# Where the expert stage of an attention and mixture-of-experts kernel loads and normalises its head sums

## The chip, the cores and the metric

The kernel runs on one core of one Trainium2 chip. The metric is the device time of one execution in microseconds. Three executions of the kernel before gave 1279.37, 1279.58 and 1282.88 us, median 1279.58 us.

## The reference, cut to what matters

For 2048 tokens of 512 features the reference computes a causal attention with 16 heads and linear position biases, and a mixture of 32 experts of which each token takes 8, and multiplies the two:

```
xn = layernorm(x)
s  = attention(xn)                 # softmax(q k^T * scale + bias) v, then @ out_w.T + out_b
h  = silu(xn @ w_gate[e]) * (xn @ w_up[e])
f  = sum over the 8 chosen experts e of  (h @ w_down[e]) * weight[token, e]
out = x + s * silu(f)
```

The attention's softmax is not divided by its sum head by head. The kernel keeps, for each head, 32 rows of unnormalised sums and one row of denominators; the division is made later, on tiles of all heads together.

## The kernel before, in words

There are three stages. The first turns and projects the inputs and makes the list of blocks: the 2048 x 8 pairs of token and expert are sorted by expert into 160 blocks of 128 rows (`NB`), an expert having four or five of them. The second is the attention, 32 passes of a head and a batch; beside it the expert weights are split into two float16 parts and written to a table in DRAM (`w_tab`, `w_parts` in the trace). The third, the expert stage, is what the change touches. It begins near 557 us of the span.

In the expert stage block `b` is gathered by POOL (`gather`, L1651) from `x_tab` into one of four buffers, turned by TensorE (`turn_block`, L843), copied by ScalarE (`take_block`, L1076), multiplied by gate and up weights (`gate_up`, L657), made a hidden value by ScalarE and VectorE (L1081, L1426, L1429, L1086, L1434), turned again (L862), multiplied by the down weights (`down`, L657, L875, L876), weighted by VectorE (`weigh`, L1448) and added by POOL's DMA into one of two sums in DRAM (`store`, L1660). PE's order in one step is: turn block b+3, gate and up of block b+2, turn the hidden value of b+1, down of b. POOL's order in one step is gather(b+7), then store(b). gather(b) waits until block b-4 is turned. store(b) waits until the scatter of block b-2 has landed, weigh(b) until that of block b-4 has landed. These DMAs are on the queue named q0.

SP issues all other DMAs, on the queue named q1, in the order written. At the stage's start it waits for the stores of the last head sums (L571), loads the denominators into `rden` (8 DMAs, L574), loads the sums of the heads into `o_T` (16 DMAs of 256 KB, L576), waits for their reciprocals (L577), stores these to `rden_dram` (8 DMAs, L579), waits until they have landed (L580), and loads them, each row repeated over the 32 rows of its head, into `rb` (4 DMAs of 1024 KB, L583). `rden` and `rb` are parts of the trace's `v_sb`, `o_T` of its `o_all`. Then come the expert weights. Three experts lie in three slots (`wslot`, `xT_all` in the trace) when the stage begins. `load_slot(g, s)` (L590 to L597) loads expert 3g + s into slot s by two DMAs (768 KB at L523, 512 KB at L524); it waits until the load before it has landed (L592, shown under L593) and until all blocks of the slot's former expert are done (`y_full`, L595, shown under L596). So expert 3 may be loaded when expert 0 is done, and expert 4 when expert 1 is done. `gate_up` and `down` wait for the weights of their expert. After the last expert SP waits for the sixteenth `ot_lo` and loads x again into `o_all` (L605, L607).

VectorE begins the stage with the wait for the denominators and their reciprocal (L1473, L1474) and then takes the first hidden values. After its first four blocks it waits for `o_T` and `rb` (L1481, L1482) and multiplies tile 0 of 16 of `o_T` by `rb` (`normalise_output`, L1463). Every eight blocks comes the next tile. ScalarE makes the high float16 half of a tile (`output_hi`, L1108), and VectorE its low half (`output_lo`, L1470), into `oT`, which lies over `rb`. PE uses `oT` only after the last block, in the output projection.

Of the kernel before, what the change touches and what calls it, by code (L numbers as in the profile page):

```python
# [21 lines left out]
def attention_times_moe_kernel(nc, x, qkv_w, qkv_b, out_w, out_b, slopes, router_w, w_gate, w_up, w_down, out):  # L22
    B, S, D = x.shape
    H = slopes.shape[0]
    HD = D // H
    E, _, I = w_gate.shape
    P = 128
    T = B * S
    NT = T // P
    C = D // P  # L30
# [13 lines left out]
    NB = T * K // P + E  # L44
    assert NB % 4 == 0 and NB * 3 <= 512
    NW = C * 2 * 2 * I + 4 * D
    WSLOTS = 3
# [15 lines left out]
    o_dram = nc.dram_tensor("o_sums", [H, HD + 1, T], F32, kind="Internal").ap()  # L63
    rden_dram = nc.dram_tensor("o_rdens", [H, T], F32, kind="Internal").ap()
# [8 lines left out]
    with ExitStack() as ctx:  # L73
# [190 lines left out]
        NR = H * T // P  # L264
# [132 lines left out]
        VAL_DONE = 9 + NT + 6  # L397
        NPROJ = 8 * TG
        HEADS = B * H
        PAIR = [(hh, b) for hh in range(2) for b in range(B)]  # L400
        NL = len(PAIR)
        AUG = 3 * HD
# [4 lines left out]
        def _(sp):  # L407
# [164 lines left out]

            for a in range(P // H):
                sp.dma_start(rden[a * H:(a + 1) * H, :], o_dram[:, HD, a * NR:(a + 1) * NR]).then_inc(den_ld, 16)  # L574
            for h in range(H):
                sp.dma_start(o_T[h * HD % P:h * HD % P + HD, h * HD // P, :], o_dram[h, 0:HD, :]).then_inc(ot_ld, 16)  # L576
            sp.wait_ge(rden_ok, 1)  # L577
            for a in range(P // H):
                sp.dma_start(rden_dram[:, a * NR:(a + 1) * NR], rden[a * H:(a + 1) * H, :]).then_inc(rden_st, 16)  # L579
            sp.wait_ge(rden_st, 16 * (P // H))  # L580
            for k in range(P // HD):
                rows = rden_dram.rearrange("(c q) t -> q c t", c=C)[k:k + 1, :, :].broadcast_to([HD, C, T])
                sp.dma_start(rb[k * HD:(k + 1) * HD, :, :], rows).then_inc(rb_ld, 16)  # L583

            sp.wait_ge(o_out, HEADS + 1)
            for i in range(2):
                sp.wait_ge(w_st[i], (E - WSLOTS + 1 - i) // 2 * 16)
# [2 lines left out]
            def load_slot(g, s):  # L590
                e = g * WSLOTS + s
                sp.wait_ge(wd_ld, g * (16 * WSLOTS) + 16 * s)  # L592
                sp.sem_inc(sp_seen, 1)  # L593
                free_at = sp.value_load(slot_wait[0:1, bass.ds(e, 1)], min_val=1, max_val=NB + 2)
                sp.wait_ge(y_full, free_at)  # L595
                sp.sem_inc(sp_seen, 1)  # L596
                load_expert(s, bass.ds(e, 1))  # L597

            with sp.Fori(0, E // WSLOTS - 1) as g:
                for s in range(WSLOTS):  # L600
                    load_slot(g + 1, s)
            for s in range(E % WSLOTS):
                load_slot(E // WSLOTS, s)

# [318 lines left out]
        def _(act):  # L923
# [165 lines left out]
            def step(b, s, blocks, hiddens):  # L1089
                if blocks:  # L1090
                    take_block(b + 3, 1 - s)
                if hiddens:
                    tanh_gate(b + 2, s)
                    hidden_hi(b + 2, s)
# [10 lines left out]
            def output_hi(t):  # L1105
# [2 lines left out]
                act.activation(oT[:, :, bass.ds(t, 1), 0, :].rearrange("p c t q -> p c (t q)"),  # L1108
                               o_T[:, :, bass.ds(t * P, P)], ACT.Copy, scale=SX).then_inc(ot_hi, 1)

            with act.Fori(0, NT) as g:
                for i in range(8):
                    step(g * 8 + i, i % 2, True, True)
                output_hi(g)
            with act.Fori(0, NB // 2 - 2 - NT * 4) as g:
                for s in range(2):
                    step(g * 2 + (NT * 8 + s), s, True, True)
            for b in range(NB - 4, NB):
                step(b, b % 2, b + 3 < NB, b + 2 < NB)

# [9 lines left out]
        def _(dve):  # L1130
# [306 lines left out]
            def take_hidden(b, s):  # L1437
                dve.wait_ge(t2, b + 3)
                dve.wait_ge(y_full, b + 1)
                dve.tensor_copy(hT[s].rearrange("p m q -> p (m q)"), bank[:, 6 + s, :].bitcast(F16)[:, 0:3 * P])\  # L1440
                    .then_inc(ht_ok, 1)
# [9 lines left out]
            def four_blocks(g, first=False, tail=False):  # L1451
                for q in range(4):
                    b, s = g * 4 + q, q % 2
                    if not (tail and q >= 2):
                        hidden(b + 2, s)
                    if not (tail and q == 3):
                        take_hidden(b + 1, 1 - s)
                    if not (tail and q >= 2):
                        hidden_lo(b + 2, s)
                    weigh(g, q, first)  # L1460
# [9 lines left out]
                dve.scalar_tensor_tensor(out=halves[:, :, 1, :], in0=o_T[:, :, bass.ds(t * P, P)], scalar=SX,  # L1470
                                         in1=halves[:, :, 0, :], op0=ALU.mult, op1=ALU.subtract).then_inc(ot_lo, 1)

            dve.wait_ge(den_ld, 16 * (P // H))  # L1473
            dve.reciprocal(rden, rden).then_inc(rden_ok, 1)  # L1474
            hidden(0, 0)
            hidden_lo(0, 0)
            hidden(1, 1)
            hidden_lo(1, 1)
            take_hidden(0, 0)
            four_blocks(0, first=True)  # L1480
            dve.wait_ge(ot_ld, 16 * H)  # L1481
            dve.wait_ge(rb_ld, 16 * (P // HD))  # L1482
            normalise_output(0)
            with dve.Fori(0, NT - 1) as g:
                four_blocks(g * 2 + 1)
                four_blocks(g * 2 + 2)
                normalise_output(g + 1)
                output_lo(g)
            with dve.Fori(0, 2) as g:
                four_blocks(g + (2 * NT - 1))  # L1490
            output_lo(NT - 1)
            with dve.Fori(0, NB // 4 - 2 - 2 * NT) as g:
                four_blocks(g + (2 * NT + 1))
            four_blocks(NB // 4 - 1, tail=True)

            def add_bias(t):
# [209 lines left out]
```

## Time and profile before

| what | value |
|---|---|
| median of three executions | 1279.58 us |
| the profiled execution's own time | 1279.87 us |
| its span | 1278.1 us |
| PE busy | 1160.2 us, 91% |
| DVE busy | 824.3 us, 64% |
| POOL busy | 812.3 us, 64% |
| q1 (SP's queue) | 191.35 MB, 46.2% of 16 engines' span |
| q0 (POOL's queue) | 84.05 MB, 33.1% |

The span is cut into 40 slices of about 32 us. A digit is a busy share in tenths. The DMA row is the mean busy share of 16 DMA engines, and GB/s what they moved. A queue's share is the time that its packets took, as a share of 16 engines over the stretch; a queue's share times the stretch is called its engine time in what follows.

### The profile page before, as it was taken

Reading aid. Unit: us, or ns where it says so; the run is one execution under the profiler, and the core shown is the slowest. Engines: PE = TensorE matmul, PEld = TensorE weight load, DVE = VectorE, ACT = ScalarE, POOL = GpSimd, SP = SyncE. Lnnn points to the kernel's source line nnn. Section 1 sums busy time; section 2 is a strip of 40 time slices with the busy share of each in tenths; the row PEclk is TensorE's granted clock in tenths of the full one; section 3 lists DMA queues with packets and bytes.
Section 4 is the critical chain, followed back from the end, with each engine's and each line's share of the span. In section 5 each row is a group of like instructions: output and inputs, shape, how many; then the busy total and the mean of one; then the engine's idle time right before and its main releaser. Section 6 shows DMA issues by size and latency. Waiting matters only on the chain.

```text
span 1278.1 us, 31331 instructions
## 1 busy us (share of the span) xinstructions
PE 1160.2 (91%) x8902; PEld 643.9 (50%) x8903; DVE 824.3 (64%) x2088; ACT 692.0 (54%) x1240; POOL 812.3 (64%) x688
## 2 busy tenths in 40 slices
PE   4898999999999999975599999999999999999993
PEld 3454334544444444443355555555555555565541
DVE  5527947888888888832355555555655555555569
ACT  3654306888888888852244444444544444444311
POOL 5643755887778887343366666666767666666552
PEclk9998999999999999988699999999999999999997
DMA  8338405898898898859789999888988889898675
GB/s 315 133 114 298 136 26 178 282 282 277 276 282 269 275 281 285 272 152 229 165 207 223 217 225 216 217 217 205 210 220 207 221 200 218 194 246 145 99 225 193
DMA packets 129930, 275.89 MB, mean 216 GB/s; under 512 B 20064, under 2 KB 46048, under 8 KB 128864
## 3 DMA queue, kind: packets, MB, share of 16 engines
q1 hardware_dynamic: 89952, 191.35, 46.2%
q0 software_dynamic: 39936, 84.05, 33.1%
q8 instruction: 18, 0.29, 0.1%
q14 instruction: 24, 0.20, 0.1%
HBM read 164.74 MB, written 110.40 MB: 215 GB/s over the span
## 4 chain that ended last, share of the span: by engine, by line
PE 58%; DVE 17%; issue 10%; DMA 7%; SPq 3%; ACT 3%; DVEq 1%; POOL 1%; ACTq 0%; POOLq 0%
PE bank L657 37%; PE bank L843 6%; DVE scratch L1345 5%; PE bank L728 4%; DVE xT_all L1372 3%; PE bank L876 3%; PE bank L875 3%; PE bank L862 2%; DMA v_sb<-o_rdens 2%; DMA xT_all<-w_parts 2%; PE bank L770 2%; DVE scratch L1512 1%; DMA o_rdens<-v_sb 1%; ACT scratch L1023 1%; DVE o_all L1503 1%
## 5 line engine op out<-in xcount | busy, mean ns | idle before, releaser
L657 PE MATMUL bank<-xT_all,scratch 128*128 x2400 | 473.8, 340 | 2.7 <-issue 0.4
L1660 POOL DMA_INDIRECT y_sum<-scratch,row_idx x160 | 257.1, 1607 | 187.2 <-DVE scratch L1448 98.3
L657 PEld LDWEIGHTS bank<-xT_all,scratch 128*128 128x128 f16 x2400 | 224.4, 98 | 132.8 <-issue 12.6
L1345 DVE CUSTOM_DVE_ANT_0 scratch<-bank,scratch 128x1024 f32<-128x1024 f32 (+7 forms) x256 | 190.7, 754 | 36.9 <-PE bank L728 31.3
L1023 ACT ACTIVATE scratch<-bank,k_bias 128x1024 f32<-128x1024 f32 (+7 forms) x256 | 185.4, 737 | 47.8 <-PE bank L770 18.7
L1651 POOL DMA_INDIRECT scratch<-x_parts,tok_idx x160 | 161.9, 1012 | 58.2 <-issue 32.2
L1426 DVE SCALAR_TENSOR_TENSOR scratch<-scratch,bank 128x192 f32<-128x192 f32 x160 | 56.5, 353 | 214.2 <-ACT scratch L1081 211.1
L1076 ACT ACTIVATE scratch<-bank 128x1024 f16<-128x1024 f16 x160 | 163.3, 1021 | 45.0 <-PE bank L843 36.4
L770 PE MATMUL bank<-scratch 128*64 128x128 f32 (+3 forms) x960 | 177.5, 426 | 5.7 <-ACT scratch L1023 3.1
L1611 POOL DMA_INDIRECT slot_list<-o_all x128 | 134.7, 1052 | 35.0 <-issue 34.9
L1086 ACT ACTIVATE scratch<-scratch 128x128 f16<-128x128 f32 x160 | 49.5, 309 | 164.2 <-DVE scratch L1429 164.2
L1081 ACT ACTIVATE scratch<-bank 128x192 f32<-128x192 f32 x160 | 52.8, 330 | 149.2 <-PE bank L657 149.2
L1448 DVE TENSOR_SCALAR scratch<-bank,slot_w 128x512 f32<-128x512 f32 x160 | 118.9, 743 | 1.5 <-PE bank L876 1.5
L843 PEld LDWEIGHTS bank<-identh,scratch 128*128 128x128 f16 x1280 | 80.4, 99 | 61.0 <-issue 39.1
L843 PE MATMUL bank<-identh,scratch 128*128 128x128 f16 x1280 | 100.0, 222 | 5.9 <-DVE scratch L1379 1.3
L657 PE MATMUL bank<-xT_all,wT 128*128 128x512 f16 x384 | 93.4, 399 | 1.6 <-issue 0.8
L1631 POOL TENSOR_TENSOR xT_all<-wT,xT_all 128x512 f16<-128x512 f32 x64 | 90.2, 1430 | 0.0
L1628 POOL CAST xT_all<-wT 128x512 f16<-128x512 f32 x64 | 38.8, 632 | 77.9 <-ACT wT L1018 77.9
L862 PE MATMUL bank<-identh,scratch 128*128 128x128 f16 x480 | 53.1, 219 | 32.2 <-DVE scratch L1435 31.0
L770 PEld LDWEIGHTS bank<-scratch 128*64 128x64 f32 x960 | 63.8, 136 | 34.3 <-ACT scratch L1023 17.8
L1372 DVE SCALAR_TENSOR_TENSOR xT_all<-wT,xT_all 128x768 f16<-128x768 f32 x64 | 73.6, 1153 | 4.0 <-ACT xT_all L1011 4.0
L1434 DVE TENSOR_TENSOR scratch<-scratch 128x128 f16<-128x128 f32 x160 | 47.6, 298 | 44.0 <-ACT scratch L1087 43.7
(166 smaller groups left out, 1725.0 us busy)
## 6 DMA issues: line engine op xcount, KB each, us to landing
w_parts<-xT_all SPq DMA_DIRECT2D x29, 768.0 KB
xT_all<-w_parts SPq DMA_DIRECT2D x29, 768.0 KB
w_parts<-xT_all SPq DMA_DIRECT2D x29, 512.0 KB, 5.8
xT_all<-w_parts SPq DMA_DIRECT2D x29, 512.0 KB, 8.1
wT<-in_L_ffn_w_gate_dram SPq DMA_DIRECT2D x32, 384.0 KB, 4.9
wT<-in_L_ffn_w_up_dram SPq DMA_DIRECT2D x32, 384.0 KB, 5.6
y_sum<-scratch SPq DMA_DIRECT2D x4, 2176.0 KB, 8.8
o_all<-_attn_hidden_states_dram SPq DMA_DIRECT2D x8, 1024.0 KB, 10.2
```

Source lines behind the costliest of these rows:

```text
L657: ins = pe.matmul(o, aT(i), b(j), start=first and k == 0, stop=last and k == 2, **kw)
L770: ins = pe.matmul(bank[VW * odd:VW * (odd + 1), 6 + l % 2, i // 2 * P:512], v_cur[l % 2][:, j, :], p_[:, i - j:QT - j:2, :], start=(j == 0 ...
L843: ins = pe.transpose(t[:, c, :], xg[q][:, c * P:(c + 1) * P], identh[:, :])
L1023: act.activation(pr[j % 2][:, 0:S - j * P], bank[:, 2 + 2 * (j % 2):4 + 2 * (j % 2), :].rearrange("p a k -> p (a k)")[:, 0:S - j * P], ACT ...
L1076: act.activation(xb[s].rearrange("p c q -> p (c q)"), bank[:, s, :].bitcast(F16), ACT.Copy).then_inc(xb_ok, 1)
L1345: dve.tensor_tensor_reduce(tb[:, at_:at_ + keys], s_[:, 0:keys], alibi[hh][:, S - keys:S], -1.0 / SS, 3.0e38, ALU.add, ALU.min, mn[:, i:i ...
L1372: ins = dve.scalar_tensor_tensor(out=to, in0=raw, scalar=SW, in1=h, op0=ALU.mult, op1=ALU.subtract)
L1448: dve.tensor_scalar(ysb[q], bank[:, 4 + q % 2, :], slot_w[:, bass.ds(g * 4 + q, 1)], None, ALU.mult)\
L1611: pool.indirect_dma_start(slots, bass.IndirectOffsetOnAxis(ap=place[:, c:c + 1].bitcast(U32), axis=0), payload[:, c, :], None).then_inc(li ...
L1631: ins = pool.tensor_tensor(slot_d[to][:, k, 1, :], raw, slot_d[to][:, k, 0, :], ALU.subtract)
L1651: pool.indirect_dma_start(xg[q], None, x_tab, bass.IndirectOffsetOnAxis(ap=tok_idx[:, b:b + 1].bitcast(U32), axis=0))\
L1660: pool.indirect_dma_start(y_sum[b % 2], bass.IndirectOffsetOnAxis(ap=row_idx[:, b:b + 1].bitcast(U32), axis=0), ysb[b % 4], None, compute_ ...
```

## The change

Block counts: `NBLK` is 2 x 2048 / 128 = 32.

- VectorE takes the reciprocal of the denominators after the hidden values of blocks 0 and 1 and the first `take_hidden`. It waits for `o_T` and `rb` after 32 blocks where it was 4, and makes a tile every four blocks where it was eight. The last low half is made after 96 blocks.
- ScalarE follows: it runs 32 blocks without a tile, then four blocks and a tile, 16 times.
- SP issues the load of expert 3 first, `load_slot(1, 0)`, which waits for expert 0's last block. Behind it come the stores of the reciprocals, the loads of `o_T`, the wait for the stores, the loads of `rb`, and then the load of expert 4 and the others.

```diff
@@ sync
             for a in range(P // H):
                 sp.dma_start(rden[a * H:(a + 1) * H, :], o_dram[:, HD, a * NR:(a + 1) * NR]).then_inc(den_ld, 16)
-            for h in range(H):
-                sp.dma_start(o_T[h * HD % P:h * HD % P + HD, h * HD // P, :], o_dram[h, 0:HD, :]).then_inc(ot_ld, 16)
-            sp.wait_ge(rden_ok, 1)
-            for a in range(P // H):
-                sp.dma_start(rden_dram[:, a * NR:(a + 1) * NR], rden[a * H:(a + 1) * H, :]).then_inc(rden_st, 16)
-            sp.wait_ge(rden_st, 16 * (P // H))
-            for k in range(P // HD):
-                rows = rden_dram.rearrange("(c q) t -> q c t", c=C)[k:k + 1, :, :].broadcast_to([HD, C, T])
-                sp.dma_start(rb[k * HD:(k + 1) * HD, :, :], rows).then_inc(rb_ld, 16)
-
             sp.wait_ge(o_out, HEADS + 1)
...
-            with sp.Fori(0, E // WSLOTS - 1) as g:
+            load_slot(1, 0)
+            sp.wait_ge(rden_ok, 1)
+            for a in range(P // H):
+                sp.dma_start(rden_dram[:, a * NR:(a + 1) * NR], rden[a * H:(a + 1) * H, :]).then_inc(rden_st, 16)
+            for h in range(H):
+                sp.dma_start(o_T[h * HD % P:h * HD % P + HD, h * HD // P, :], o_dram[h, 0:HD, :]).then_inc(ot_ld, 16)
+            sp.wait_ge(rden_st, 16 * (P // H))
+            for k in range(P // HD):
+                rows = rden_dram.rearrange("(c q) t -> q c t", c=C)[k:k + 1, :, :].broadcast_to([HD, C, T])
+                sp.dma_start(rb[k * HD:(k + 1) * HD, :, :], rows).then_inc(rb_ld, 16)
+            for s in range(1, WSLOTS):
+                load_slot(1, s)
+            with sp.Fori(0, E // WSLOTS - 2) as g:
                 for s in range(WSLOTS):
-                    load_slot(g + 1, s)
+                    load_slot(g + 2, s)
@@ scalar
+            with act.Fori(0, NBLK // 2) as g:
+                for s in range(2):
+                    step(g * 2 + s, s, True, True)
             with act.Fori(0, NT) as g:
-                for i in range(8):
-                    step(g * 8 + i, i % 2, True, True)
+                for i in range(4):
+                    step(g * 4 + (NBLK + i), i % 2, True, True)
                 output_hi(g)
@@ vector
-            dve.wait_ge(den_ld, 16 * (P // H))
-            dve.reciprocal(rden, rden).then_inc(rden_ok, 1)
             hidden(0, 0)
             hidden_lo(0, 0)
             hidden(1, 1)
             hidden_lo(1, 1)
             take_hidden(0, 0)
+            dve.wait_ge(den_ld, 16 * (P // H))
+            dve.reciprocal(rden, rden).then_inc(rden_ok, 1)
             four_blocks(0, first=True)
+            with dve.Fori(0, NBLK // 4 - 1) as g:
+                four_blocks(g + 1)
             dve.wait_ge(ot_ld, 16 * H)
             dve.wait_ge(rb_ld, 16 * (P // HD))
             normalise_output(0)
             with dve.Fori(0, NT - 1) as g:
-                four_blocks(g * 2 + 1)
-                four_blocks(g * 2 + 2)
+                four_blocks(g + NBLK // 4)
                 normalise_output(g + 1)
                 output_lo(g)
-            with dve.Fori(0, 2) as g:
-                four_blocks(g + (2 * NT - 1))
+            with dve.Fori(0, 1) as g:
+                four_blocks(g + (NBLK // 4 + NT - 1))
             output_lo(NT - 1)
```

## Rows read from the trace of the kernel before

**Rows 1.** The page's 40 slices: tenths busy, granted clock, DMA share.
```profile
PE   4898999999999999975599999999999999999993
PEclk9998999999999999988699999999999999999997
DMA  8338405898898898859789999888988889898675
```

**Rows 2.** Waits between 557 and 700 us: us in total, times, longest.
```profile
PE bank L862 <- DVE scratch L1435: 30.1, 2, 26.7
DVE o_all L1463 <- DMA v_sb<-o_rdens: 29.0, 1, 29.0
POOL y_sum L1660 <- DMA y_sum<-scratch,row_idx: 11.6, 4, 5.4
DVE v_sb L1474 <- DMA v_sb<-o_sums: 9.6, 1, 9.6
```

**Rows 3.** Timeline: start, us, instruction [idle before <- releaser]; the last is block 3.
```profile
564.83 0.33 ACT L1081 ACTIVATE scratch<-bank 128x192 f32<-128x192 f32 x1 [3.36 <-PE bank L657]
567.27 1.75 DVE L1474 RECIPROCAL v_sb<-v_sb 128x256 f32<-128x256 f32 x1 [9.59 <-DMA v_sb<-o_sums]
570.64 0.34 PE L862 MATMUL bank<-identh,scratch 128*128 128x128 f16 x3 [3.33 <-DVE scratch L1435]
...
588.93 0.74 DVE L1448 TENSOR_SCALAR scratch<-bank,slot_w 128x512 f32<-128x512 f32 x1
```

**Rows 4.** VectorE's weighting of blocks 15 and 18, same columns.
```profile
663.97 0.74 DVE L1448 TENSOR_SCALAR scratch<-bank,slot_w 128x512 f32<-128x512 f32 x1
...
675.49 0.74 DVE L1448 TENSOR_SCALAR scratch<-bank,slot_w 128x512 f32<-128x512 f32 x1
```

**Rows 5.** SP's queue of DMA issues, same columns; the last two are experts 3 and 4.
```profile
566.05 7.46 SPq L576 DMA_DIRECT2D o_all<-o_sums  x16
...
592.37 2.21 SPq L583 DMA_DIRECT2D v_sb<-o_rdens  x4
...
596.75 0.37 SPq L524 DMA_DIRECT2D xT_all<-w_parts  x1
...
636.38 0.33 SPq L523 DMA_DIRECT2D xT_all<-w_parts  x1
```

**Rows 6.** DMA queues between 566 and 592 us: packets, MB, share.
```profile
q1 hardware_dynamic: 1090, 4.36, 72.5%
```

**Rows 7.** DMA queues between 592 and 621 us.
```profile
q1 hardware_dynamic: 865, 5.51, 75.1%
```

**Rows 8.** DMA queues between 574 and 580 us.
```profile
q1 hardware_dynamic: 236, 1.29, 101.0%
q0 software_dynamic: 2, 0.01, 0.6%
```

**Rows 9.** DMA queues between 598 and 616 us.
```profile
q1 hardware_dynamic: 466, 3.34, 82.2%
q0 software_dynamic: 309, 0.79, 21.5%
```

**Rows 10.** DMA queues between 636 and 646 us, a weight load among blocks.
```profile
q0 software_dynamic: 501, 1.15, 59.3%
q1 hardware_dynamic: 288, 1.31, 36.4%
```

**Rows 11.** DMA queues between 640 and 700 us, the steady stage.
```profile
q0 software_dynamic: 3501, 8.25, 66.4%
q1 hardware_dynamic: 1058, 4.67, 24.0%
```

**Rows 12.** A group of lines between 557 and 1206 us: busy us, mean ns.
```profile
L1470 DVE SCALAR_TENSOR_TENSOR v_sb<-o_all,v_sb (+1 forms) x16 | 10.9, 682 | 0.0
```

**Rows 13.** A window: busy PE, PEld, DVE, ACT, POOL; clock, DMA share, GB/s.
```profile
664.00:900.00 236.00, 233.29 (x1717) 139.37 (x1716) 136.60 (x384) 114.18 (x253) 160.62 (x123) 1.00 0.89 215
```

**Rows 14.** SP's wait for the sixteenth tile, and x loaded after it.
```profile
SPq L607 <- DVE v_sb L1470: 20.3, 1, 20.3
```

More of the change, by code:

```diff
@@ L399, in attention_times_moe_kernel @@
         HEADS = B * H
+        NBLK = 2 * T // P
         PAIR = [(hh, b) for hh in range(2) for b in range(B)]
@@ L1109, in output_hi @@
                                o_T[:, :, bass.ds(t * P, P)], ACT.Copy, scale=SX).then_inc(ot_hi, 1)
+            with act.Fori(0, NBLK // 2) as g:
+                for s in range(2):
+                    step(g * 2 + s, s, True, True)
             with act.Fori(0, NT) as g:
-                for i in range(8):
-                    step(g * 8 + i, i % 2, True, True)
+                for i in range(4):
+                    step(g * 4 + (NBLK + i), i % 2, True, True)
                 output_hi(g)
-            with act.Fori(0, NB // 2 - 2 - NT * 4) as g:
+            with act.Fori(0, (NB - 4 - NBLK) // 2 - NT * 2) as g:
                 for s in range(2):
-                    step(g * 2 + (NT * 8 + s), s, True, True)
+                    step(g * 2 + (NBLK + NT * 4 + s), s, True, True)
             for b in range(NB - 4, NB):
@@ L1484, in _ @@
             with dve.Fori(0, NT - 1) as g:
-                four_blocks(g * 2 + 1)
-                four_blocks(g * 2 + 2)
+                four_blocks(g + NBLK // 4)
                 normalise_output(g + 1)
                 output_lo(g)
-            with dve.Fori(0, 2) as g:
-                four_blocks(g + (2 * NT - 1))
+            with dve.Fori(0, 1) as g:
+                four_blocks(g + (NBLK // 4 + NT - 1))
             output_lo(NT - 1)
-            with dve.Fori(0, NB // 4 - 2 - 2 * NT) as g:
-                four_blocks(g + (2 * NT + 1))
+            with dve.Fori(0, NB // 4 - 1 - NBLK // 4 - NT) as g:
+                four_blocks(g + (NBLK // 4 + NT))
             four_blocks(NB // 4 - 1, tail=True)
```

## The prediction

> **What bounds the kernel now.** I read the page's slices first [rows 1]. TensorE stands at 9 tenths nearly everywhere. The exception in the middle, 7, 5, 5, 9 in PE's digits, is the start of the expert stage, near 557 to 640 us, and PE's clock falls there too. Then I read the waits of that stretch [rows 2]. VectorE waits 9.6 us for the denominators and 29.0 us for `rb`, and PE waits 30.1 us in all for a hidden value, 26.7 of them at once. The timeline [rows 3] shows the first one cost PE 3.33 us: ScalarE's tanh began at 564.83 and ended 0.33 later, and VectorE could have gone on then, but did its reciprocal until 569.0. Outside this stretch the stage is held by PE: 233.3 us busy in 236 at full clock [rows 13]. The step of a block there is (675.49 - 663.97) / 3 = 3.84 us [rows 4]. So what can be had is PE's two gaps and the slow clock behind them.
>
> The resource to watch is the DMA engines. In the steady stage they are busy to 0.89 [rows 13], and the DMA row of the page has 8 and 9 from there on [rows 1]. The loads of 2 x 4.19 MB (`o_T` and `rb`) are moved by the change into a stage that has a tenth of its DMA time free.
>
> **What each transfer costs in engine time.** A gather and a scatter are 0.262 MB each (128 rows of 2 KB). q0 took 66.4% of 60 us for 8.25 MB [rows 11]: 39.8 us, 4.83 us per MB, 2.53 us for the pair of one block. q1 took 24.0% of 60 us for 4.67 MB of weights, 3.08 us per MB, 4.0 us for an expert's 1.31 MB. From 566 to 592, `o_T` and the reciprocals took 72.5% of 26 us = 18.9 us [rows 6]. From 592 to 621, `rb` and expert 3 took 75.1% of 29 us = 21.8 us [rows 7], so `rb` takes 17.8 us. In the steady stage a step of 3.84 us needs 2.53 for its pair and, at some 4.7 blocks per expert, 0.86 for weights: 3.39, a share of 0.88, which agrees with the 0.89 of the window.
>
> **The change, part by part.**
> The reciprocal behind `take_hidden(0, 0)`: the denominators had landed by 567.27 [rows 3]; VectorE now comes to the wait near 569, so it waits for nothing. Behind it in the queue is `hidden(2)`, whose product PE makes later than that, so 1.75 us of reciprocal lie under gate and up of block 2. Gain 3.3 us of PE. If the denominators were late, VectorE and, one step on, PE would stand for just that time; bounds 0 and the old 9.6, I take 0.
>
> The wait for `rb` behind 32 blocks: the 26.7 us of PE go, if nothing else is late. In the old order block 3 was weighted at 588.93 [rows 3]; now at 585.6. Block 18 would follow at 585.6 + 15 x 3.84 = 643.2, against 675.49 [rows 4]: 32.3 us is the most that can be had, the slow clock behind the stall included.
>
> Tiles every four blocks: 16 instructions each on ScalarE and twice VectorE, as before, 682 ns each on VectorE [rows 12]. VectorE and ScalarE have over a third of the steady stage idle (136.6 and 114.2 us busy in 236, [rows 13]). None is added, so 0. If the cover is gone, each tile costs at most 0.68 + 0.68 us, but that holds for the old order too.
>
> SP: load of expert 3. It waits for expert 0's blocks. Expert 0 and 1 together have nine, since expert 4 was asked for at 636.38 [rows 5], right after block 8. The reference's router gives the first expert 509 tokens, four blocks. So it is issued at 585 us (588.5 had it five). Queue q1, which moved `o_T` from 566 to 590, now lies idle until 585. That is what the new order gives away. Behind it SP issues the stores, 16 loads (7.46 us of issuing, [rows 5]), and the four of `rb` when the stores have landed, near 597. Then it waits for block 8 and issues expert 4, behind everything else on q1.
>
> When is block 18, the first of expert 4, weighted? Engine time from 585: expert 3, 4.0; `o_T` with the reciprocals, 18.9; `rb`, 17.8; expert 4, 4.0; together 44.7 us. q0 must have moved the scatters of blocks 4 to 14 and the gathers of 12 to 21 (up to block 11 they are issued), 21 transfers = 10.5 pairs, 26.6 us. The sum is 71.3 us at a share of 1.0, so 656 us; with 2 to 3 us until the last gather is turned, multiplied and weighted, 659. At PE's own pace 643 would do, so DMA binds. Gain 675.5 - 659 = 16.5 us.
>
> Second way, by what q0 gets. While q1 has its large loads in line, q0 got 0.79 MB in 18 us [rows 9], 44 GB/s, and from 574 to 580 next to nothing [rows 8], though a gather had been issued. In old order this hurt little, since the first blocks had been gathered ahead and nothing followed. Expert 3's load takes 8 us and PE reaches block 5 at 593. `o_T` and `rb` take 36.7 / 0.822 = 44.6 us, until 638. q0 moves 1.97 MB in it, 3.75 pairs, which brings the landed scatters to block 8 and, with four buffers, the weighting to 12. Expert 4's load with 115 GB/s for q0 [rows 10] brings 1.5 pairs by 646, expert 5's, issued at 647, as much by 655. That is block 15 at 655. The remaining three at 3.5 us, midway between 2.53 us for a pair alone and the 4.56 us of a pair at 115 GB/s, give 665.5. Gain 10 us.
>
> After block 18 POOL has no lead left. A pair takes 4.56 us beside a weight load (0.524 MB at 115 GB/s), 0.7 more than PE's step, for two blocks: 1.4 us for each load until the lead is back, I take two loads, 3 us. The first way then gives 13.6 us, the second 10. I take 12. SP's late wait for the sixteenth tile, 20.3 us [rows 14], goes, and x is loaded right behind the last weights; PE isn't waiting there, so 0 of either sign.
>
> Sum: 1279.87 (the profiled execution) - 12 = 1267.9. That execution was 0.3 above the median of 1279.58, so 1267.6; I say **1267.5 us**.
>
> **Rivals.**
> *A, the forecast, DMA gives back some two thirds.* 1261 to 1274.
>
> *B, no new wait.* All of 32.3 us: 1279.6 - 32.3 = 1247.3. For it: from 566 to 592 PE ran its first five blocks at full step beside q1's loads. Against it: 71.3 us of engine time would have to pass in 58. The Trainium skill, "DMA: Bandwidth & Descriptors", section "Bandwidth", gives 341 GB/s for a 1 MB transfer and 425 for 16 MB; by it the two loads would take some 20 to 25 us, an estimate from that page, and B would hold. This trace disagrees: 1.29 MB in 6 us at 101% share is 215 GB/s [rows 8].
>
> *C, the stall only moves.* q0 is shut out wholly while `o_T` and `rb` move. PE stops when its four buffers are used, near block 8 at 604, until 593 + 37 = 630, and ten pairs at 4.56 us then bring block 18 to 675.6, which is where it was. 1279.6, within 4. For it: the 0.01 MB of [rows 8]. Against: the 0.79 MB of [rows 9]. The Trainium skill's page "DMA: Bandwidth & Descriptors", section "Queues, rings and completion order", says that a DMA engine takes turns between queues by whole packets, several descriptors to a turn; by it the queue with the larger rows has the larger share, q0 is slowed but not shut out, and the result is A's and not C's. The 3.34 to 0.79 MB of [rows 9] agrees.
>
> *D, slower: expert 4's weights.* They are last in q1 behind 9.8 MB. PE needs them right after block 15. If q1, sharing with q0, moves 11.1 MB at the 131 GB/s of [rows 10], they land at 585 + 85 = 670. Block 18 comes 11.5 us after block 15's place [rows 4], at 681.5: 6 us later than before, 1285.6. It decides when they land after 664, below 11.1 / 79 = 141 GB/s. Against it: q1 kept 3.34 MB in 18 us, 186 GB/s, with q0 at its side [rows 9].
>
> *E, slower: the lead never comes back.* Each of 27 later weight loads costs 1.4 us more: 1267.5 + 35 = 1302. Against it: before, POOL waited on scatters only 11.6 us in all up to 700 [rows 2], and caught up between loads.
>
> **How the numbers follow.** 0.3% is 3.8 us, about what a measurement of this kernel can tell from no change. A has 0.59, B 0.09, C 0.19, D 0.10, E 0.03. Faster by over 0.3% is below 1275.7: B and nearly all of A, 0.67. Within: C and a few of A, 0.20. Slower: D and E, 0.13. For the range I go down to 1252, on the way to B (its clean case is left out), and up to 1283, which takes C whole and leaves D and E.
>
> **What would show it.** The 26.7 us wait at L862 and the 29.0 us wait at L1463 gone. Expert 3's load issued near 585, `rb` near 597, expert 4 in line behind it. From 593 to 655 blocks at 5 to 11 us each, with POOL's stores waiting for scatters and VectorE for them. Block 18 weighted between 655 and 666, and 3.84 us a step after 680. Wrong would be: block 18 near 643 (B) or at 675 and later (C, D), PE waiting for `w_parts` (D), or a step of 4 us and more after 700 (E).

## The result and the profile after

The changed kernel took 1272.49 us (median of 8, 1263.99 to 1276.28), the kernel before 1279.41 us beside it (median of 8, 1274.27 to 1282.88). The ratio is 0.9939, with an interval of 0.9909 to 0.9968: some 4 to 12 us faster. In a later comparison on another occasion it was 0.9965 (0.9946 to 0.9983), 2 to 7 us. The profiled execution took 1272.72 us, with a span of 1270.9.

The slices of the changed kernel's page, to be laid beside [rows 1]:

```profile
PE   4898999999999999989699999999999999999993
PEclk9998999999999999999899999999999999999997
DMA  8339415989898898848998989898999989987675
```

The hole in the middle, 7, 5, 5 in PE's digits, has become 8, 9, 6 in the same three slices. In slices this wide the clock's dip is nearly gone; it has moved to shorter stops, as the windows further down show. The DMA digit 4 in the middle is q1 standing idle before expert 3's load.

The waits of the changed kernel between 557 and 700 us answer to [rows 2]. Lines have shifted: L848 turns a gathered block (843 before), L1669 is the store (1660).

```profile
POOL y_sum L1669 <- DMA y_sum<-scratch,row_idx: 44.1, 13, 6.2
PE bank L848 <- DMA scratch<-x_parts,tok_idx: 17.0, 7, 5.7
```

Both waits for the denominators and for `rb` are gone. In their place POOL waits for its own scatters, 44.1 us in 13 waits, where it had 11.6; while it stands at a store it issues no gather, and so PE waits for gathers, seven times, 5.7 us at most. That is one long stall turned into several short ones, and 16.2 of PE's 17.0 us of waiting lie before 645 us. The stops also cost clock: between 624 and 632 us PE's granted clock was 0.57, near the lower of its two levels, 1.2 of 2.4 GHz (the columns are those of [rows 13]):

```profile
624.00:632.00 8.00, 4.38 (x20) 2.53 (x21) 0.47 (x1) 1.02 (x1) 2.38 (x2) 0.57 1.04 246
```

SP's queue in the changed kernel, to [rows 5]; the load at 602.62 is expert 4's, the one at 645.08 expert 5's:

```profile
582.99 0.35 SPq L525 DMA_DIRECT2D xT_all<-w_parts  x1
...
588.05 7.78 SPq L597 DMA_DIRECT2D o_all<-o_sums  x16
595.87 1.84 SPq L601 DMA_DIRECT2D v_sb<-o_rdens  x4
602.62 0.36 SPq L525 DMA_DIRECT2D xT_all<-w_parts  x1
...
645.08 0.33 SPq L525 DMA_DIRECT2D xT_all<-w_parts  x1
```

SP's wait before that last load is for expert 4's landing, and it is long (in total, times, longest):

```profile
SPq L585 <- DMA xT_all<-w_parts: 64.0, 4, 40.9
```

The two queues while the large loads move, 598 to 640 us of the changed kernel:

```profile
q1 hardware_dynamic: 1215, 7.69, 70.9%
q0 software_dynamic: 1211, 2.86, 33.8%
```

Their shares make 104.7%: the engines are full. q0 gets 2.86 MB in 42 us, 68 GB/s; PE's own step would want 0.524 MB in 3.84 us, 136 GB/s.

VectorE's weighting of blocks 3, 15 and 18, to [rows 3, 4]:

```profile
583.68 0.74 DVE L1456 TENSOR_SCALAR scratch<-bank,slot_w 128x512 f32<-128x512 f32 x1
...
650.21 0.74 DVE L1456 TENSOR_SCALAR scratch<-bank,slot_w 128x512 f32<-128x512 f32 x1
...
662.64 0.74 DVE L1456 TENSOR_SCALAR scratch<-bank,slot_w 128x512 f32<-128x512 f32 x1
```

Laid side by side, all blocks' weightings give this table (us of the span, one profiled execution each, read from such rows):

| block | 3 | 8 | 13 | 18 | 32 | 80 | 152 | last |
|---|---|---|---|---|---|---|---|---|
| before | 588.9 | 636.9 | 655.8 | 675.5 | 729.1 | 913.8 | 1191.9 | 1213.2 |
| changed | 583.7 | 603.4 | 641.1 | 662.6 | 716.5 | 906.5 | 1183.7 | 1205.0 |
| gain | 5.2 | 33.5 | 14.7 | 12.9 | 12.6 | 7.3 | 8.2 | 8.2 |

By block 8 all of the old stall is won. By block 18 it is down to 12.9, and another 5.3 us go between blocks 32 and 80. In a second trace of the changed kernel ("The changed kernel again", below) the gain was 14.9 us at block 18, 11.4 at block 80 and 11.0 at the last block.

The window that answers to [rows 13] shows PE 228.99 us busy where it was 233.29, since it takes in the late gathers after 700 us:

```profile
664.00:900.00 236.00, 228.99 (x1688) 137.77 (x1686) 138.29 (x384) 113.41 (x252) 155.70 (x121) 0.99 0.90 212
```

### The profile page after: what moved, and what is told of

Same layout as the page of the kernel before. It is cut to its first block, busy times and chain, and to the rows that moved or that the text cites. A ratio compares the mean times of both kernels' runs of the same rounds, so it can differ in the third digit from the quotient of the medians.

```text
span 1270.9 us, 31430 instructions
## 1 busy us (share of the span) xinstructions
PE 1158.2 (91%) x8902; PEld 643.7 (51%) x8903; DVE 825.1 (65%) x2088; ACT 692.9 (55%) x1240; POOL 811.4 (64%) x688
## 4 chain that ended last, share of the span: by engine, by line
PE 53%; DVE 19%; issue 13%; DMA 7%; POOL 4%; ACT 3%; DVEq 1%; SPq 0%; POOLq 0%; ACTq 0%
PE bank L662 34%; DVE scratch L1353 5%; PE bank L848 5%; DMA scratch<-x_parts,tok_idx 5%; PE bank L733 4%; DVE xT_all L1380 3%; PE bank L881 2%; PE bank L880 2%; POOL y_sum L1669 2%; PE bank L867 2%; PE bank L775 2%; POOL scratch L1660 1%; DVE scratch L1521 1%; DVE scratch L1526 1%; DVE o_all L1512 1%
## 5 line engine op out<-in xcount | busy, mean ns | idle before, releaser
L1669 POOL DMA_INDIRECT y_sum<-scratch,row_idx x160 | 254.9, 1593 | 185.9 <-DMA y_sum<-scratch,row_idx 104.4
L848 PE MATMUL bank<-identh,scratch 128*128 128x128 f16 x1280 | 98.9, 220 | 30.4 <-DMA scratch<-x_parts,tok_idx 23.8
L848 PEld LDWEIGHTS bank<-identh,scratch 128*128 128x128 f16 x1280 | 78.8, 98 | 86.9 <-issue 66.2
L1597 POOL TENSOR_TENSOR scratch<-scratch 128x512 f16<-128x512 f32 x32 | 49.2, 1544 | 38.0 <-ACT scratch L961 38.0
```

Of the source, the lines that this page charges most:

```text
L848: ins = pe.transpose(t[:, c, :], xg[q][:, c * P:(c + 1) * P], identh[:, :])
L1669: pool.indirect_dma_start(y_sum[b % 2], bass.IndirectOffsetOnAxis(ap=row_idx[:, b:b + 1].bitcast(U32), axis=0), ysb[b % 4], None, compute_ ...
```

## The experiments

Each kernel was timed beside the kernel before, and each ratio below is to the median of before on the same chip. There were three chips: 1276.48 us (the changed kernel again, the small loads, SP's old order, `rb` in quarters), 1277.68 us (the reciprocal alone, `o_T` early, the two with rows of 2 KB) and 1280.35 us (half removed, the two of "Finer still", the quiet stretch). Between chips, ratios are compared and not times. A block's place is read from one profiled execution of each kernel. The theory is that the loads of `o_T` and `rb` fill the DMA engines and so starve the gathers and scatters of q0. The rivals were the denser tiles and loops, the order of SP itself, PE's clock, and the late weights of expert 4.

### The changed kernel again

> The changed kernel itself, on the chip of the three others, as the thing they are compared with. Expected as recorded before: 5 to 9 us under the kernel before, with q1's loads of o_T and rb from 588 to 642 us of the span and block 18 weighted near 662.

Measured: 1272.73 us, 0.9965 (0.9946 to 0.9983). Block 18 at 660.6, last block at 1202.2. The span of the profiled execution was 1268.4. Less gained than in the first comparison; the intervals overlap. PE's waits for gathers up to 700 us were 15.0 us in all, so the picture is the same in both traces.

### The large loads nearly removed

```diff
-                sp.dma_start(o_T[h * HD % P:h * HD % P + HD, h * HD // P, :], o_dram[h, 0:HD, :]).then_inc(ot_ld, 16)
+                sp.dma_start(o_T[h * HD % P:h * HD % P + HD, h * HD // P, 0:P], o_dram[h, 0:HD, 0:P]).then_inc(ot_ld, 16)
...
-                rows = rden_dram.rearrange("(c q) t -> q c t", c=C)[k:k + 1, :, :].broadcast_to([HD, C, T])
-                sp.dma_start(rb[k * HD:(k + 1) * HD, :, :], rows).then_inc(rb_ld, 16)
+                rows = rden_dram.rearrange("(c q) t -> q c t", c=C)[k:k + 1, :, :].broadcast_to([HD, C, T])[:, :, T - P:T]
+                sp.dma_start(rb[k * HD:(k + 1) * HD, :, T - P:T], rows).then_inc(rb_ld, 16)
...
-                dve.tensor_tensor(o_T[:, :, bass.ds(t * P, P)], o_T[:, :, bass.ds(t * P, P)], rb[:, :, bass.ds(t * P, P)],
+                dve.tensor_tensor(o_T[:, :, bass.ds(t * P, P)], o_T[:, :, 0:P], rb[:, :, T - P:T],
```

> The changed kernel with the loads of o_T and rb cut to one tile of 16 each (0.26 MB for 4.19), every tile's product being made from that one tile; output hence not the reference's. Theory DMA (the loads share the engines with gathers and scatters and PE waits for gathers): the 20 us that the changed kernel still loses between block 8 and block 18 go, block 18 near 643, 24 to 27 us under the changed kernel's 1272, so near 1248. Rival tiles (the tile every four blocks and the extra loops cost what is missing): no more than 5 us under the changed kernel. Rival clock (PE slow for other reasons): the same.

Measured: 1246.84 us, 0.9761 (0.9740 to 0.9781), 26 us under the changed kernel. Block 18 was weighted at 641.66; the waits of this kernel between 557 and 700 us:

```profile
POOL y_sum L1669 <- DMA y_sum<-scratch,row_idx: 4.9, 5, 1.3
PE bank L848 <- DMA scratch<-x_parts,tok_idx: 0.8, 1, 0.8
```

All tiles, loops and copies are there as in the changed kernel, so the rival tiles falls, and so does a slow clock with a cause of its own: the granted clock was 1.00 from 600 to 664 us, where the changed kernel had 0.92. The step from block 32 to 152 is 3.856 us, and 3.857 in the kernel before. Between blocks 32 and 96 alone, where the tiles come every four blocks, it is 3.864 against 3.842: the denser tiles cost 1.4 us at most.

### Half of it removed

```diff
-                sp.dma_start(o_T[h * HD % P:h * HD % P + HD, h * HD // P, :], o_dram[h, 0:HD, :]).then_inc(ot_ld, 16)
+                sp.dma_start(o_T[h * HD % P:h * HD % P + HD, h * HD // P, 0:P], o_dram[h, 0:HD, 0:P]).then_inc(ot_ld, 16)
...
-                dve.tensor_tensor(o_T[:, :, bass.ds(t * P, P)], o_T[:, :, bass.ds(t * P, P)], rb[:, :, bass.ds(t * P, P)],
+                dve.tensor_tensor(o_T[:, :, bass.ds(t * P, P)], o_T[:, :, 0:P], rb[:, :, bass.ds(t * P, P)],
```

> The changed kernel with o_T's loads cut to one tile of 16 (every tile's product is made from it; output not the reference's), rb's loads whole. Theory DMA: the loss goes with the engine time of the large loads; half of it gone, PE's lead absorbs more than half of the rest: 1252 to 1260. Rival (rb's loads alone, the later half, make the loss): the same as the changed kernel within 3 us.

Measured: 1262.43 us, 0.9863 (0.9832 to 0.9893). Block 18 at 651.3. With 641.7 for none of the bytes (the run above) and 660.6 (662.6 in the first trace) for all, each of the two loads of 4.2 MB costs 9 to 11 us. It is linear within these numbers; I had expected the second half to be cheaper, and 1252 to 1260 us. In this order and with rows of 8 KB the price thus goes by the bytes. That it is the same in another order or with other rows does not follow, and the runs below show that it is not.

### The reciprocal alone

```diff
@@ of the kernel before, vector
-            dve.wait_ge(den_ld, 16 * (P // H))
-            dve.reciprocal(rden, rden).then_inc(rden_ok, 1)
             hidden(0, 0)
...
             take_hidden(0, 0)
+            dve.wait_ge(den_ld, 16 * (P // H))
+            dve.reciprocal(rden, rden).then_inc(rden_ok, 1)
             four_blocks(0, first=True)
```

> The kernel before with only the reciprocal moved behind the first take_hidden. Theory: PE's gap of 3.3 us goes and the clock is better in the first ten us, so PE's first blocks come 5 us earlier, but rb still ends when the loads are done; the reciprocal itself comes 1.4 us later, so the stores and rb come no earlier. Then VectorE's wait at the first tile takes the gain back: the same as before within 2 us. Rival: the gain stays, 3 to 5 us under the kernel before.

Measured: 1277.81 us, 0.9998 (0.9982 to 1.0014): no difference. The trace says why. VectorE's and PE's waits in this kernel between 557 and 700 us:

```profile
DVE o_all L1463 <- DMA v_sb<-o_rdens: 33.6, 1, 33.6
PE bank L862 <- DVE scratch L1435: 28.0, 1, 28.0
```

Block 3 came at 582.4, 6.5 us earlier, but `rb` landed when it landed, and the wait grew from the 29.0 of [rows 2] to 33.6.

### SP's old order under the new waits

```diff
+            for h in range(H):
+                sp.dma_start(o_T[h * HD % P:h * HD % P + HD, h * HD // P, :], o_dram[h, 0:HD, :]).then_inc(ot_ld, 16)
+            sp.wait_ge(rden_ok, 1)
...
+                sp.dma_start(rb[k * HD:(k + 1) * HD, :, :], rows).then_inc(rb_ld, 16)
             sp.wait_ge(o_out, HEADS + 1)
...
-            load_slot(1, 0)
-            sp.wait_ge(rden_ok, 1)
...
```

All lines between the first and the last come back to where the kernel before has them; expert 3 stands behind them.

> The changed kernel's VectorE and ScalarE (reciprocal later, first tile after 32 blocks, one every four), but SP's order of the kernel before: o_T, stores, rb, then expert 3. It asks what the new order of SP itself is worth. Theory DMA: the loads begin at 566 instead of 583, so 8 to 15 us under the changed kernel, unless expert 3, last in line, lands after block 13 is through; it would land near 623 to 630 and PE wants it at about 615, so part of that is given back: 2 to 10 us under. Rival (PE waits for expert 3 as for everything else in a full queue): 5 us or more above the changed kernel.

Measured: 1268.31 us, 0.9931 (0.9904 to 0.9959), against the changed kernel's 0.9965 in the same job. Block 18 at 656.4, 4 to 6 us earlier. PE waited for gathers 12.2 us in all up to 700 and not for a weight load. So in the whole change it is the late first wait that gains (with the reciprocal, which gains nothing alone), and the new order of SP seems to cost some 4 us. The two intervals overlap a little, so the 4 us rest on the places of block 18 as well.

### o_T early, rb behind expert 3

```diff
+            for h in range(H):
+                sp.dma_start(o_T[h * HD % P:h * HD % P + HD, h * HD // P, :], o_dram[h, 0:HD, :]).then_inc(ot_ld, 16)
+            sp.wait_ge(rden_ok, 1)
+            for a in range(P // H):
+                sp.dma_start(rden_dram[:, a * NR:(a + 1) * NR], rden[a * H:(a + 1) * H, :]).then_inc(rden_st, 16)
...
             load_slot(1, 0)
-            sp.wait_ge(rden_ok, 1)
...
             sp.wait_ge(rden_st, 16 * (P // H))
```

> The changed kernel with o_T alone put back to its early place, rb whole behind expert 3 as in the change. Theory DMA (q1 idle from 566 to 583 is what the new order gives away): 3 to 8 us under the changed kernel, block 18 near 655, between the old order's 656 and better. Rival (only what stands behind expert 3 counts): half of the changed kernel's loss goes, 10 us under.

Measured: 1264.85 us, 0.9899 (0.9877 to 0.9921), 8 us under the changed kernel's 0.9965. In time this lies at the edge of what was expected and does not rule out the rival's 10. Block 18 at 656.3 does: half of the loss gone would be 651, as in the run with half of the bytes. From 566 to 583 q1 now moved 3.42 MB, where the changed kernel moved 0.03. Its block 18 is that of the old order; the difference between the two in time, 0.9899 and 0.9931, is inside the intervals.

### rb in quarters

`load_rdens(k)` is the k-th of rb's four DMAs; o_T and the stores stand early, as in the run above.

```diff
...
+            load_slot(1, 0)
+            sp.wait_ge(rden_st, 16 * (P // H))
+            load_rdens(0)
+            load_slot(1, 1)
+            load_rdens(1)
+            load_slot(1, 2)
+            load_rdens(2)
+            load_slot(2, 0)
+            load_rdens(3)
...
```

> The changed kernel with o_T loaded at once behind the denominators (as before the change), and the four loads of rb one each behind the loads of experts 3, 4, 5 and 6. Theory DMA: q1 no longer idles from 566 to 583, and between the weights q0 gets its turn, so POOL's lead is not used up: block 18 at 645 to 652, 10 to 18 us under the changed kernel. Rival: if it is the sum of large rows ahead of PE in q1 that counts and not when they are moved, block 18 stays at 660 or later and the time within 3 us of the changed kernel.

Measured: 1265.47 us, 0.9919 (0.9893 to 0.9945). Block 18 at 657.8, not 645 to 652; the time is 6 us under the changed kernel by the ratios, not 10 to 18, and no better than with `o_T` early alone. A quarter (1 MB in rows of 8 KB) with the weights before it still holds q0 off for longer than POOL's lead: the step went to 8.9 us after block 10 and 9.2 after block 16. Moving the loads without making them gentler did little for block 18.

### The changed kernel with rows of 2 KB

```diff
-            for h in range(H):
-                sp.dma_start(o_T[h * HD % P:h * HD % P + HD, h * HD // P, :], o_dram[h, 0:HD, :]).then_inc(ot_ld, 16)
+            by_place = o_dram.rearrange("(c q) d t -> q d c t", c=C)
+            for j in range(T // 512):
+                for k in range(P // HD):
+                    sp.dma_start(o_T[k * HD:(k + 1) * HD, :, j * 512:(j + 1) * 512],
+                                 by_place[k, 0:HD, :, j * 512:(j + 1) * 512]).then_inc(ot_ld, 16)
...
```

`rb` is cut by columns in the same way, into 16 DMAs; `by_place` is `o_dram` seen as quarter, row, chunk and token.

> The changed kernel, its o_T and rb loads in the same place of SP's order and with the same bytes, but cut by columns so that every contiguous piece is 2 KB and not 8 KB (o_T 16 DMAs as before, rb 16 for 4). Theory rows: q0 is short because an engine that turns to q1 has large pieces to move; with pieces of q0's own size q0's share between 595 and 635 us rises from 57 to 79 GB/s to over 100, and the large loads cost less engine time per MB (x, loaded in 2 KB pieces, cost 2.9 us per MB, o_T 4.3): block 18 at 645 to 655, 7 to 15 us under the changed kernel. Rival bytes: only the bytes count; block 18 at 660 to 664, the time within 3 us of the changed kernel. Rival small pieces: more packets cost more; slower than the changed kernel.

Measured: 1268.33 us, 0.9925 (0.9904 to 0.9947). The time is 5 us under the changed kernel by the ratios, where 7 to 15 were expected. Block 13 came at 626.2, 15 us before the changed kernel's 641. But block 18 came at 664.0. The queues from 595 to 640 us, first of the changed kernel's second trace and then of this kernel (packets, MB, share):

```profile
q1 hardware_dynamic: 1380, 8.48, 69.7%
q0 software_dynamic: 1384, 3.23, 35.0%
```

```profile
q1 hardware_dynamic: 3999, 7.28, 65.9%
q0 software_dynamic: 1970, 4.60, 42.0%
```

PE's longest wait in this kernel, and SP's issues of `rb` and of expert 4:

```profile
PE bank L667 <- DMA xT_all<-w_parts: 14.3, 1, 14.3
```

```profile
601.62 27.50 SPq L606 DMA_DIRECT2D v_sb<-o_rdens  x16
629.91 1.86 SPq L525 DMA_DIRECT2D xT_all<-w_parts  x1
```

q0 moved 4.60 MB in these 45 us and 3.23 in the changed kernel. So the size of q1's pieces changes how the two queues share: q0's part of the bytes rose from 28% to 39%. PE ran on until block 15 and then stood 14.3 us for expert 4's weights, which came last in q1. This is rival D's place and its wait. There is a second reason why they may have been late: SP took 27.50 us to issue the 16 DMAs of `rb`, where it took 1.84 for four, and so issued expert 4 at 629.91 and not at 602.62. No run parts the late issue from the place behind everything else in q1. The engine time per MB of q1 was 0.659 x 45 / 7.28 = 4.1 us, and 0.697 x 45 / 8.48 = 3.7 in the changed kernel: small pieces are not cheaper in engine time, though I had expected that they would be.

### Quarters with rows of 2 KB

The edits of the last two together, with `o_T` early.

> The spread order of before (o_T at once, a quarter of rb behind each of experts 3 to 6) with 2 KB pieces. Theory rows: the steps of 6 to 9 us that each quarter of rb cost in 8 KB pieces shrink to 4 to 5; block 18 near 646, block 32 near 700, time 1248 to 1256. Rival bytes: as the spread order with 8 KB pieces, 1262 to 1268.

Measured: 1258.59 us, 0.9857 (0.9830 to 0.9884). Block 18 at 646.0, block 32 at 700.2. Both parts were needed: small pieces, so that q0 has its turn, and the weights ahead of them, so that nothing that PE wants stands behind. The time is a little above what was expected, since the step from block 32 to 152 is 3.918 us and not 3.857. The trace shows what holds it. These are waits between 900 and 1180 us, long after the last large load:

```profile
POOL y_sum L1682 <- DMA y_sum<-scratch,row_idx: 45.1, 19, 4.3
PE bank L861 <- DMA scratch<-x_parts,tok_idx: 6.4, 9, 1.6
```

The kernel before has 19.0 us in 12 waits for scatters there, and none of PE for a gather, at the same DMA share of 0.88. POOL had not got its lead back in this execution.

### Finer still

```diff
-        NBLK = 2 * T // P
+        NBLK = 5 * T // P
...
+            for n in range(16):
+                load_o(n)
+                load_rdens(n)
+                load_slot((4 + n) // WSLOTS, (4 + n) % WSLOTS)
```

`load_o(n)` and `load_rdens(n)` load 256 KB each in rows of 2 KB. The first of the two runs has no `load_o` in this loop: it loads `o_T` early. With `NBLK` at 80 the first tile comes after 80 blocks.

> o_T at once behind the denominators, rb in 16 pieces of 256 KB and 2 KB rows, one behind each weight load of experts 3 to 18; the first tile after 80 blocks. Theory DMA (what costs is a piece that keeps q0 out longer than POOL's lead): a piece of 1.2 us engine time with a weight load costs nothing visible; only o_T's 16 loads remain. Block 18 near 642 to 646, time 1250 to 1256, 3 to 8 us under the spread order with four quarters (1258.6). Rival lead (o_T alone uses up POOL's lead and it never comes back): the step stays near 3.91 us, 1256 to 1260.

> As e14, but o_T too is cut into 16 pieces, one with each of rb's: nothing large is in q1 before block 80. Each weight load then carries 0.52 MB more, engine share (2.53 x 4.7 + 4.0 + 1.5) / 18 = 0.97 up to block 80. Theory lead: POOL keeps its lead at the start and PE waits for no gather before the share nears 1; 1247 to 1253. Rival bytes: at 0.97 the gathers are late now and then, as many us as e14; 1252 to 1258.

Measured: 1260.32 us, 0.9855 (0.9825 to 0.9886), with `o_T` early, and 1257.91 us, 0.9832 (0.9801 to 0.9864), with both in pieces. Block 18 came at 645.3 and 642.8, so the second has all of the 32 us at that point. Both times lie above the ranges of the theories, the second within its rival's range and the first 0.3 us over it. In the first the step from block 32 to 152 was 3.920 us, as its rival said. The second lost later what it had won: block 80 stood at 891.7, where the kernel without the large loads had 881.7. Its windows, before and after the pieces end:

```profile
620.00:900.00 280.00, 264.03 (x1958) 158.56 (x1956) 144.79 (x420) 125.90 (x281) 178.32 (x139) 1.00 0.94 230
900.00:1180.00 280.00, 274.02 (x2026) 164.59 (x2024) 168.78 (x466) 137.62 (x305) 190.12 (x145) 1.00 0.89 203
```

From block 32 to 80 the step was 4.06 us, (891.7 - 697.0) / 48. The bytes still have a price, but a smaller one. At block 80 this kernel is 10.0 us behind the one without the large loads, the kernel with quarters in rows of 2 KB 6.5 us, and the changed kernel 21 to 25. At the last block the changed kernel is 23 to 25 us behind, and these two and the quarters in rows of 2 KB 12 to 14. These three are the fastest versions with the reference's whole work; their intervals don't part them.

### A quiet stretch

```diff
+            for s in range(WSLOTS):
+                load_slot(3, s, 8)
```

`load_slot(3, s, 8)` loads an eighth of the columns of experts 9 to 11.

> The changed kernel, but the weights of experts 9, 10 and 11 are loaded to one eighth only (the rest of a slot keeps an older expert's values; output not the reference's), so that q1 is nearly quiet for some 13 blocks near block 35. Theory lead (POOL fell behind between blocks 8 and 18 and never catches up, which is why the changed kernel's step later is 3.89 us and not 3.86): POOL catches up in the quiet stretch, waits for VectorE again afterwards, and the step from block 56 on is 3.86: 3 to 5 us under the changed kernel. Rival (something else of the change sets the step, as the denser tiles or the loops): the step stays 3.89, at most 1 us under it.

Measured: 1269.43 us, 0.9919 (0.9891 to 0.9948), 6 us under the changed kernel's 0.9965 and 3 under its 0.9939; some of this can be the bytes left out. The step was 3.866 us from block 32 to 56 and 3.844 from 104 to 152, but 3.923 between. The changed kernel's second trace had 3.890, 3.892 and 3.855 without the quiet stretch, and POOL had caught up in it by itself. So there was no lost lead for the quiet stretch to give back, and the run can't test the theory. It does show one thing against it: from block 56 to 104 POOL was ahead (its waits at a store were 26.3 us for VectorE and 9.6 for a scatter), PE waited for no gather, and the step was still 3.923 and not 3.86. What makes these 0.06 us a block is open.

## Why the prediction was right, and where it was off

The forecast was 1267.5 us, in a range of 1252 to 1283. Measured were 1272.49, a gain of 7 us in the medians where 12 were forecast, and some 4 us in the second comparison. So the time, the sign and the mechanism came as forecast, and the gain was a third to two thirds of its size.

**The waits that go.** Shown. PE's first gap and its slow clock gave 5.2 us by block 3, where I had 3.3: the clock of the first blocks was the part I left out. From 565 to 575 us the granted clock was 0.84 before and 1.00 after. It was also 0.57 and 0.79 from 557 to 565, before the gap, and with a single trace of the kernel before nothing shows that this part is the change's. The reciprocal found its data there: it began at 568.68 without a wait. It is worth nothing by itself, as the run with it alone shows.

**What is late next.** Shown, and in the place forecast: not the tiles, not VectorE, but q0. With the loads cut the kernel came to 1246.84; rival B's 1247.3 was the price of a change whose loads cost nothing. Block 18 was forecast at 659 by engine time and at 665.5 by q0's share, and came at 662.6 and 660.6. The sum of engine times, with shares of before, was thus good to 4 us, but that is in part luck. It let DMA bind up to block 18. In the trace DMA let go near block 14, at 646.6 us, and the four blocks after it came at 3.6 to 4.6 us each. It had no term for the slow clock between the stops. The kernel without the large loads had block 14 at 626.2 and block 18 at 641.7, so the whole loss of some 20 us was there by block 14. The second way had q0's rate too low, 44 GB/s for 68. It put block 12 at 638 and block 18 another 27.5 us on; measured were 634.4 and 28.2 us. At 68 GB/s its own count would have reached block 14 by 638, so it had started the count too far on, and the two errors nearly cancelled.

**Rival C**, a stall merely moved, falls: q0 was slowed, not shut out. **Rival D** did not occur: expert 4, issued at 603, kept SP waiting for 40.9 us and had landed by 645, and PE was through with block 15 only at 650. It was 5 us away; in the run with rows of 2 KB, where q0 was served better and PE came sooner, it came.

**The term that was mis-sized** is the one for the time after block 18. I gave two weight loads, 3 us, until POOL's lead was back. In the first trace it was not back for some 60 blocks: between block 32 and 80 the changed kernel lost another 5.3 us (12.6 to 7.3), at 3.96 us a step. This was no even loss. Block 45 alone came 7.6 us after block 44: PE waited for one gather and then ran some 3 us at the lower level of its clock (granted 0.50 from 766 to 768 us).

```profile
764.95 0.92 PE L848 MATMUL bank<-identh,scratch 128*128 128x128 f16 x8 [2.19 <-DMA scratch<-x_parts,tok_idx]
```

The waits between 700 and 1200 us, kernel before and then changed kernel:

```profile
POOL y_sum L1660 <- DVE scratch L1448: 51.2, 45, 2.6
POOL y_sum L1660 <- DMA y_sum<-scratch,row_idx: 36.5, 24, 4.1
```

```profile
POOL y_sum L1669 <- DMA y_sum<-scratch,row_idx: 60.3, 31, 4.7
POOL y_sum L1669 <- DVE scratch L1456: 34.0, 27, 2.5
PE bank L848 <- DMA scratch<-x_parts,tok_idx: 6.8, 9, 2.2
```

Before, POOL mostly waits for VectorE: it is ahead, and a late scatter costs nothing. In the changed kernel it more often waits for a scatter, and PE for a gather. The second trace of the same kernel was ahead again sooner:

```profile
POOL y_sum L1669 <- DVE scratch L1456: 68.3, 56, 2.5
POOL y_sum L1669 <- DMA y_sum<-scratch,row_idx: 25.3, 20, 2.9
```

There PE waited for no gather after 700 us, and the loss between blocks 32 and 80 was 2.0 us. So rival E is true in small: a lead once used up can come back late, at a different block in each execution, and in the run with quarters in rows of 2 KB it had not come back by 1180 us. What sets when is open; the run made for it did not decide. The sum of the prediction left 13.5 us by the first way, after this term of 3 us, and 10 by the second, from which it did not take the term off; 12 lay between them. The 12.9 by block 18 less 5.3 is 7.6, close to the 7 us measured in the medians and in the spans (1278.1 to 1270.9).

## What to carry to other kernels

A load moved out of a stall and under work is free only as far as the queues that feed this work have engine time left: add each queue's share of the engines over the stretch, with the moved bytes in it, before taking the stall's whole length as the gain. Cut such a load into pieces of the size of the small transfers it competes with, and put what the bound engine needs next ahead of each piece; here neither did much alone, and even both left 12 us of the price. After such a burst, look at the stages behind it too: late transfers can go on when the burst is long over. A wait taken away in front of a later wait for the same transfer gains nothing.

## What the runs showed of the hardware that was not expected

- How two queues share the engines depends on the size of their pieces: with rows of 8 KB in q1, q0 had 28% of the bytes (3.23 of 11.71 MB in 45 us), with rows of 2 KB 39% (4.60 of 11.88). The sum was about the same, 260 and 264 GB/s. With rows of 8 KB the two queues moved the same number of packets by the profile's count, 1384 and 1380; with rows of 2 KB it was 1970 to 3999. The Trainium skill's page "DMA: Bandwidth & Descriptors", section "Queues, rings and completion order", says that an engine takes turns between queues by whole packets. The sign of the change agrees with it, and so does one to one; the two to one with small rows is not explained, and no run shows whether the profile's packet is that page's.
- The Trainium skill's page "DMA: Bandwidth & Descriptors", section "Bandwidth", gives 341 GB/s for 1 MB and 425 for 16 MB, for loads over 128 partitions issued from GpSimd. The loads of `o_T` and `rb` write 32 partitions each, so rival B's 20 to 25 us applied these figures outside their case, and the runs here don't test them. Measured were 306 GB/s at most over 10 us (585 to 595 us of the changed kernel, both queues), and 251 to 264 over the long stretches.
- The cost of the large loads to the blocks, in the changed kernel's order and rows, was linear in their bytes, 9 to 11 us for each 4.2 MB, though POOL works up to four blocks ahead.
- SP took 27.50 us to issue the 16 DMAs of `rb` in rows of 2 KB, behind 16 of `o_T`, and 1.84 us for four in rows of 8 KB. Nothing here shows what held it.
